# Routed expert tiles in unsplit float32, transfers laid out by head, and the slots between the tiles counted anew

**Profile.** How to read it: one execution, slowest core, us unless ns; L and a number is a source line. 1 busy time by engine, 2 the same in 40 slices (tenths; PEclk the granted TensorE clock), 3 DMA queues, 4 the chain that set the end, 5 groups by cost and what they waited for, 6 DMA issues and landing times. The chain is left out here.

```text
span 455.1 us, 6197 instructions
## 1 busy us (share of the span) xinstructions
PE 315.1 (69%) x1854; PEld 214.8 (47%) x1854; DVE 313.8 (69%) x939; ACT 175.6 (39%) x350; POOL 191.9 (42%) x151
## 2 busy tenths in 40 slices
PE   0796655770660387888995896986744489898882
PEld 0685544650530254455563564553333368444641
DVE  4768899663490598999463766663494986938795
ACT  1313512620100342443662553553330375884810
POOL 2564744682200463654757676683334500000032
PEclk9999869896585598999996999998858598999798
DMA  8946489688863236354352342330500700000011
GB/s 275 268 148 190 108 178 142 129 247 147 175 78 96 77 93 163 91 141 125 94 147 69 83 131 76 108 105 2 185 0 3 242 0 2 0 0 0 0 48 47
DMA packets 45952, 47.91 MB, mean 105 GB/s; under 512 B 4926, under 2 KB 43192, under 8 KB 45497
## 3 DMA queue, kind: packets, MB, share of 16 engines
q1 hardware_dynamic: 43615, 42.12, 37.2%
q0 software_dynamic: 1872, 4.22, 2.8%
q10 hardware_dynamic: 432, 1.18, 0.9%
HBM read 35.44 MB, written 15.87 MB: 113 GB/s over the span
## 5 line engine op out<-in xcount | busy, mean ns | idle before, releaser
L495 POOL TENSOR_TENSOR wl<-wr,wh 128x704 fp32r<-128x704 f32 x23 | 39.5, 1716 | 91.0 <-ACT wh L619 66.8
L1217 PE MATMUL bank<-KS,QS 112*128 112x128 bf16 (+3 forms) x128 | 35.6, 322 | 34.5 <-DVE mx L940 32.6
L702 ACT ACTIVATE PT<-bank 128x512 f32<-128x512 f32 (+1 forms) x88 | 44.8, 558 | 28.4 <-PE bank L1236 28.1
L940 DVE TENSOR_REDUCE mx<-bank 128x1 f32<-128x384 f32 (+3 forms) x88 | 52.1, 635 | 0.8 <-PE bank L1218 0.3
L1556 POOL TENSOR_TENSOR left<-xn,x 128x256 f32<-128x256 f32 x8 | 7.0, 897 | 85.0 <-DVE xn L1783 85.0
L1217 PEld LDWEIGHTS bank<-KS,QS 112*128 112x128 bf16 x128 | 12.8, 101 | 53.6 <-DVE mx L940 49.9
L1235 PE MATMUL bank<-QS,KS 115*128 115x512 bf16 (+3 forms) x128 | 33.1, 321 | 1.5 <-ACT PT L702 1.2
L1853 PE MATMUL lbank<-u,w_ai 128*128 128x512 f32 x72 | 31.3, 593 | 1.9 <-issue 1.9
L912 DVE TENSOR_TENSOR xl<-bank,xh 128x256 fp32r<-128x256 f32 x23 | 9.7, 421 | 31.0 <-ACT xh L632 30.7
L502 POOL TENSOR_TENSOR xl<-wr,xh 88x512 fp32r<-88x512 f32 x23 | 29.8, 1296 | 1.0 <-DVE xh L926 0.7
L518 POOL TENSOR_TENSOR small<-small,mhalf 128x16 f32<-128x16 f32 x8 | 24.4, 3050 | 12.2 <-DVE small L986 12.2
(11 more groups left out here) (292 smaller groups left out, 957.8 us busy)
## 6 DMA issues: line engine op xcount, KB each, us to landing
wr<-w_dram SPq DMA_DIRECT2D x23, 352.0 KB
wr<-in_w_chunks_dram SPq DMA_DIRECT2D x23, 176.0 KB
KS<-parts_dram SPq DMA_DIRECT2D x12, 256.0 KB, 8.7
xs_dram<-x SPq DMA_DIRECT2D x1, 2967.0 KB, 25.9
x<-xs_dram SPq DMA_DIRECT2D x23, 129.0 KB, 2.1
w_dram<-in_w_chunks_dram SPq DMA_DIRECT2D x11, 256.0 KB, 4.7
QS<-yt_dram SPq DMA_DIRECT2D x2, 1024.0 KB, 7.0
parts_dram<-wp SPq DMA_DIRECT2D x12, 128.0 KB
```

What stands on the lines that cost most here:

```text
L495: pool.tensor_tensor(tile_w(wl[:, load % 3]), wr[:, load % 2, 0:WD], tile_w(wh[:, load % 3]).bitcast(F32), ALU.subtract).then_inc(wl_ready, 1)
L702: act.activation(PT[:, k % 8, 0:n], bank[k % 2][:, 0:n], ACT.Exp, scale=float(DH) ** -0.5).then_inc(P_ready, 1)
L940: dve.tensor_reduce(mx[:, b * TB + i, heads[0]:heads[-1] + 1], bank[k % 2][:, 0:len(heads) * n].rearrange("p (h n) -> p h n", n=n), AX.X, ...
L1217: pe.matmul(out, QS[0:R_MAX, b, h, i * P:(i + 1) * P], KS[0:R_MAX, b, h, 0:n], start=True, stop=False)
```

**Starting point.**

| what | value |
|---|---|
| median of 3 runs | 457.42 us |
| profiled execution: its own time / its span | 456.96 us / 455.1 us |
| busy PE / DVE / ACT / POOL over the span | 315.1 / 313.8 / 175.6 / 191.9 us |
| 100 to 150 us: busy PE / DVE / ACT / POOL | 18.03 / 23.13 / 4.75 / 7.47 us |
| 150 to 200 us (pass A): busy PE / DVE | 37.15 / 42.34 us |
| 250 to 300 us (pass B): busy PE / DVE / ACT | 42.03 / 34.97 / 25.23 us |
| layer 1 begins (first piece of the chain of waits) | 351.61 us |
| GpSimd's weight splits, L495 and L502, x23 each | 39.5 and 29.8 us |
| VectorE's split of the gathered rows, L912, x23 | 9.7 us |
| VectorE's maxima of scores, L940, x88 | 52.1 us |
| L1853, 36 float32 products of 512 columns in the code | 72 matmul instructions |

**Computes.**

```python
x = L0_attn_hidden_states                       # (2, 512, 256) float32
xn = _layernorm(x)
# attention: 16 blocks of 32 keys, the best 4 for each query and head
q, k, v = xn @ Wq.T, xn @ Wk.T, xn @ Wv.T; q, k = rope(q), rope(k)
gate = einsum('bshd,bnhd->bhsn', q, block_means(k))
p = softmax(where(selected & causal, q @ k.T * d ** -0.5, -1e30))
s = rms_norm_per_head(p @ v) @ Wo.T
# gate: routed and shared experts
g = silu(einsum('td,edh->teh', x, w_gate)) * einsum('td,edh->teh', x, w_up)
routed = einsum('teh,ehd,te->td', g, w_down, comb)
shared = silu(x @ sw_gate) * (x @ sw_up) @ sw_down
x = x + s * silu(routed + shared)
```

**Patch.** Five things change. (1) Routed tiles are multiplied in float32, with one matmul for each product: the splits of tile weights, gathered rows and hidden rows, and their buffers, go; ScalarE alone copies the rows and hidden rows out of PSUM. (2) Tile weights are loaded straight into four buffers instead of two; two of them lie over the shared expert's weights. (3) `parts_dram` and `bias_dram` are laid out by head, so that their writes run over 128 rows; each of the six stacked blocks of `QS` is a read of its own; the 19 constant rows of `KS` are read as 16 and 3. (4) Slots per step: 4 in the six shared steps, then 3 up to step 19, then 4. (5) `second_choice` comes ahead of the slots of its step, and `add_experts` moves within the last slots.

```diff
+WBUF = 4
+CHUNK_LOADS = [2, 1, 0, 0]
+BLOCKS = [(level, first) for first in range(3) for level in range(3 - first)]
-DVE_STEP = B_SLOT // SLOTS
-B_SLOTS = 3
-BIAS_LOAD = 4
-MAX_LOAD = [7, 13]
+A_SLOTS, B_SLOTS = 3, 4
+DVE_STEP = SHARED + -(-(B_SLOT - SHARED * SLOTS) // A_SLOTS)
+BIAS_LOAD = 5
+MAX_LOAD = [8, 15]
 def first_slot(s):
-    return min(s, DVE_STEP) * SLOTS + max(s - DVE_STEP, 0) * B_SLOTS
+    return (min(s, SHARED) * SLOTS + min(max(s - SHARED, 0), DVE_STEP - SHARED) * A_SLOTS
+            + max(s - DVE_STEP, 0) * B_SLOTS)
...
-        parts_dram = nc.dram_tensor("parts_dram", (B, 2, 3, DH, H, S), BF16, kind="Internal").ap()
-        bias_dram = nc.dram_tensor("bias_dram", (B, NBLK, H, S), BF16, kind="Internal").ap()
+        parts_dram = nc.dram_tensor("parts_dram", (B, 2, 3, H, DH, S), BF16, kind="Internal").ap()
+        bias_dram = nc.dram_tensor("bias_dram", (B, H, NBLK, S), BF16, kind="Internal").ap()
...
             def key_constants(b):
-                sp.dma_start(KS[R_BIAS:R_ALL, b, :, :],
-                             spread(a["c_kconst"][:, b * S:(b + 1) * S], 1, H)).then_inc(kconst_ready[b], 16)
+                for rows in (slice(R_BIAS, R_MAX), slice(R_MAX, R_ALL)):
+                    sp.dma_start(KS[rows, b, :, :],
+                                 spread(a["c_kconst"][rows.start - R_BIAS:rows.stop - R_BIAS, b * S:(b + 1) * S], 1, H)
+                                 ).then_inc(kconst_ready[b], 16)
...
             def load_weights(n):
...
-                sp.wait_ge(wh_ready, load - 1)
-                sp.wait_ge(wl_ready, load - 1)
-                if n >= 2:
-                    sp.wait_ge(whd_ready, n - 1)
-                    sp.wait_ge(wld_ready, n - 1)
+                if n < 2:
+                    sp.wait_ge(wh_ready, SCH - n)
+                    sp.wait_ge(wl_ready, SCH - n)
+                else:
+                    sp.wait_ge(down_done, SHARED + max(n - WBUF + 1, 0))
...
             def stack_parts(b, halves):
...
-                        sp.dma_start(parts_dram[b, which, level, :, half * 8:(half + 1) * 8, :].rearrange("d h t -> h d t"),
+                        sp.dma_start(parts_dram[b, which, level, half * 8:(half + 1) * 8].rearrange("h d t -> (h d) t"),
                                      parts[n % 4][:, level, :]).then_inc(parts_out[n % 4], 16)
...
-                    src = parts_dram[b, which].rearrange("l d h t -> (l d) h t")
-                    row = 0
-                    for first in range(3):
-                        count = 3 - first
-                        rows = slice(row, row + count * DH)
+                    src = [parts_dram[b, which, level].rearrange("h d t -> d h t") for level in range(3)]
+                    for block, (of_q, of_k) in enumerate(BLOCKS):
+                        rows = slice(block * DH, (block + 1) * DH)
                         if which == 0:
-                            sp.dma_start(QS[rows, b, :, :], src[0:count * DH]).then_inc(q_stacked[b], 16)
+                            sp.dma_start(QS[rows, b, :, :], src[of_q]).then_inc(q_stacked[b], 16)
                         else:
-                            for r in range(row, row + count * DH, DH):
-                                sp.dma_start(KS[r:r + DH, b, :, :], src[first * DH:(first + 1) * DH]
-                                             ).then_inc(k_stacked[b], 16)
+                            sp.dma_start(KS[rows, b, :, :], src[of_k]).then_inc(k_stacked[b], 16)
...
             def gate_up(n):
-                w = (SCH + n) % 3
-                pe.wait_ge(wl_ready, SCH + n + 1)
-                pe.wait_ge(xl_ready, 2 * B + n + 1)
+                pe.wait_ge(w_in[n % WBUF], 32 * (n // WBUF + 1) + 16 * CHUNK_LOADS[n % WBUF])
+                pe.wait_ge(xh_ready, 2 * B + n + 1)
...
                 for k in range(KD):
-                    part = slice(k * GU, (k + 1) * GU)
-                    rows = slice(k * P, (k + 1) * P)
-                    ins = split_matmul(pe, bank[3][:, 0:GU], tile_x(xh, n)[:, rows], tile_x(xl, n)[:, rows],
-                                       tile_w(wh[:, w])[:, part], tile_w(wl[:, w])[:, part], k == 0, k == KD - 1)
+                    ins = pe.matmul(bank[3][:, 0:GU], tile_x(n)[:, k * P:(k + 1) * P], tile_w(n)[:, k * GU:(k + 1) * GU],
+                                    start=(k == 0), stop=(k == KD - 1))
...
             def expert_down(n):
-                pe.wait_ge(gTl_ready, n + 1)
-                pe.wait_ge(wld_ready, n + 1)
+                pe.wait_ge(gh_ready, SHARED + n + 1)
...
-                    ins = split_matmul(pe, bank[7][:, 0:D], tile_g(gh, n)[:, rows], tile_g(gl, n)[:, rows],
-                                       down_w(xh, n)[0:EP, part], down_w(xl, n)[0:EP, part], c == 0, c == 1)
+                    ins = pe.matmul(bank[7][:, 0:D], tile_g(n)[:, c * P:(c + 1) * P], down_w(n)[:, c * D:(c + 1) * D],
+                                    start=(c == 0), stop=(c == 1))
```

More of the change, by code:

```diff
@@ L207, in layer0 @@
         wr = m.sb("wr", [P, 2, WT])
-        wh = m.sb("wh", [P, 3, 3, 256], F32R)
-        wl = m.sb("wl", [P, 3, 3, 256], F32R)
         spare = x_out[:, :, :].rearrange("p t d -> p (t d)")
@@ L219, in layer0 @@
         early = Mem(nc, early_ctx)
+        wh = early.sb("wh", [P, SCH, 3, 256], F32R)
+        wl = early.sb("wl", [P, SCH, 3, 256], F32R)
         wp_h = early.sb("wp_h", [P, KD, 776], F32R)
@@ L246, in layer0 @@
         early_ctx.close()
+        wt = m.sb("wt", [P, 2, WT])
+        xt = m.sb("xt", [P, 2, D])
+        gt = m.sb("gt", [EP, 2, 2 * P])
+        oT = m.sb("oT", [P, 512])
+        msT = m.sb("msT", [48, 2, 512], BF16)
+        m.sb("shared_weights_end", [P, 2 * SCH * 3 * 256 - 2 * WT - 4 * 512])
         th = m.sb("th", [P, 512])
@@ L253, in layer0 @@
         PT = m.sb("PT", [P, 8, 512])
-        oT = m.sb("oT", [P, 512])
         y = m.sb("y", [P, T, D])
@@ L257, in layer0 @@
         small = m.sb("small", [P, 3, TB, HG])
-        msT = m.sb("msT", [48, 2, 512], BF16)
         wo_h = m.sb("wo_h", [P, KD, D], F32R)
@@ L293, in layer0 @@
         yt_out = [m.sem(f"yt_out{i}") for i in range(XBUF)]
-        gTl_ready, ty_ready = m.sem("gTl_ready"), m.sem("ty_ready")
-        whd_ready, wld_ready, yt_in = m.sem("whd_ready"), m.sem("wld_ready"), m.sem("yt_in")
-        w_in = [m.sem("w_in0"), m.sem("w_in1")]
+        ty_ready = m.sem("ty_ready")
+        yt_in = m.sem("yt_in")
+        w_in = [m.sem(f"w_in{i}") for i in range(WBUF)]
         wh_ready, wl_ready = m.sem("wh_ready"), m.sem("wl_ready")
@@ L325, in chunk_w, with tile_w, down_w, tile_x @@
             return w.rearrange("p (k n) -> p k n", n=2 * P)
[L327 to L337, removed]
+        w_bufs = [wr[:, 0, :], wr[:, 1, :], wt[:, 0, :], wt[:, 1, :]]
+        def tile_w(n):
+            return w_bufs[n % WBUF][:, 0:WD]
+        def down_w(n):
+            return w_bufs[n % WBUF][0:EP, WD:WT]
+        def tile_x(n):
+            return xt[:, n % 2, :]
+        def tile_g(n):
+            return gt[:, n % 2, :]
         def tile_gb(n):
@@ L374, in load_weights @@
                 first = sp.value_load(expert[0:1, n:n + 1], min_val=0, max_val=(E - 1) * EH)
-                load = SCH + n
-                sp.wait_ge(wh_ready, load - 1)
-                sp.wait_ge(wl_ready, load - 1)
-                if n >= 2:
-                    sp.wait_ge(whd_ready, n - 1)
-                    sp.wait_ge(wld_ready, n - 1)
-                sp.dma_start(wr[:, load % 2, 0:WD].rearrange("p (k j) -> p k j", j=EH),
-                             w_dram[:, :, bass.ds(first, EH)]).then_inc(w_in[load % 2], 16)
+                if n < 2:
[3 more added lines that the diff above has]
+                    sp.wait_ge(down_done, SHARED + max(n - WBUF + 1, 0))
+                sp.dma_start(tile_w(n).rearrange("p (k j) -> p k j", j=EH),
+                             w_dram[:, :, bass.ds(first, EH)]).then_inc(w_in[n % WBUF], 16)
                 rows = a["w_chunks"][0:ECH].rearrange("c p k n -> (c p) k n")
-                sp.dma_start(wr[0:EP, load % 2, WD:WT].rearrange("p (h n) -> p h n", h=2),
+                sp.dma_start(down_w(n).rearrange("p (h n) -> p h n", h=2),
                              rows[bass.ds(first, EH), KD, :].rearrange("(h p) n -> p h n", p=EP)
-                             ).then_inc(w_in[load % 2], 16)
+                             ).then_inc(w_in[n % WBUF], 16)
             def load_rows(n):
@@ L395, in stack_bias @@
                 for f in range(2):
-                    sp.dma_start(bias_dram[b, :, f * 8:(f + 1) * 8, :].rearrange("n h t -> h n t"),
+                    sp.dma_start(bias_dram[b, f * 8:(f + 1) * 8].rearrange("h n t -> (h n) t"),
                                  biasT[:, f, :]).then_inc(bias_out, 16)
                 sp.wait_ge(bias_out, 32 * (b + 1))
-                sp.dma_start(QS[R_BIAS:R_MAX, b, :, :], bias_dram[b]).then_inc(q_stacked[b], 16)
```

(72 more changed lines are left out.)

**Outcome.** The edit saved 7.6% of the run time.

The changed kernel takes 423.0 us (median of 4 runs, 420.38 to 425.81) against 458.08 us before on the same chip: a ratio of 0.9236, 95% interval 0.9166 to 0.9305. Its profiled execution has a span of 424.0 us against 455.1 us, so 31.1 us are to be found in the two traces.

A forecast was written before the change was run, and what follows sets the result against it. Two holes, in which TensorE waits, and two passes were taken to set the pace. The terms -15 -3 +6 -14 summed to -26 us, giving 431 us, 8 times in 10 between 416 and 447.

The forecast's parts named there:

- the hole before tile 0: First hole, 12.75 us waiting for gathered rows: writes over all engines and earlier second choice shorten it by perhaps 3 us.
- pass A: First pass of scores: fourteen tiles instead of ten, VectorE busier but losing about 0.84 us of splits a tile; 6 us longer.
- pass B: Second pass of scores: nine tiles instead of thirteen, down products no longer waiting for VectorE; 14 us shorter, dearer products included.
- 10 us of waits for VectorE: Pass B: down products no longer wait for VectorE, 10 us in three such waits, one of 4.46 us.
- GpSimd's splits were largely hidden: Routed tiles' splits on GpSimd: claimed to be largely hidden, with no term of their own in the sum.
- The hole before tile 2: Second hole, 16.88 us, constants on one engine: reading them in 16 and 3 rows plus two more buffers takes about 15 us off.
- the way to be slower that the prediction named: Second hole becomes a wait for stacked parts; half-clocked TensorE pays dearer products twice, about 20 us: 464 us; slower 0.08.
- The dearer products: TensorE's float32 products of a routed tile: from about 1.66 to 2.11 us by column count, 10 us over 23 tiles.

**Why the prediction was right, and where its steps were off.**

The prediction gave 431 us (416 to 447) by a sum of four terms: -15 (TensorE's idle time, the hole, before tile 2), -3 (the hole before tile 0), +6 (pass A, the first pass of scores), -14 (pass B, the second pass); 423.0 us was measured. The direction and the range held. Between the two traces the terms measured -9.0, +1.6, +3 and -28.5 us. One had the wrong sign, and the one that gained most was taken at half its size. Two came out 10.6 us worse together and two 17 us better, so that the total came out so near is in part luck.

**The main cause is the tiles that are no longer split.** With the same transfers and the same slots, split tiles took 441.68 and 446.88 us and unsplit tiles 423.54 us. In their traces pass B took 109.9 us and 89.8 us, and TensorE's idle time in it was 19.6 us and 2.7 us; with the new slots, too, pass B took 97.6 us split and 81.8 us unsplit. With the old slots, the stretch from the rows of tile 0 to pass B went from 87.1 to 82.2 us as well. The waits that went were TensorE's own, before the tiles' products: 10.0 us for VectorE's split of the hidden rows, 6.7 us that the profile leaves unnamed and that in all five cases end 0.10 us after VectorE's split of the gathered rows, and 1.0 us for GpSimd's split of the weights. So it was VectorE, with the attention's work in its queue, that held TensorE up. That the gain is not weights loaded further ahead is shown by the changed kernel with three weight buffers instead of four, which by the program loads them one step later than the split kernel did: 425.49 us, and a pass B of the same 82 us.

**Pass B, predicted -14 us, measured -28.5 us (110.3 to 81.8 us).** The mechanism was named, the size was not. The prediction counted 10 us of waits for VectorE and left out the 6.8 us that the list of waits gave to "issue", though they stood before the same kind of products and were VectorE's too. It was right that GpSimd's splits were largely hidden (1.0 us). The clock that TensorE was granted in that window rose from 0.92 to 1.00 as its idle time went. Step by step, pass B went from 110.3 to 109.9 us by the new transfers, to 89.8 us by unsplit tiles, and to 81.8 us by the slots (nine tiles in it for thirteen). The last 8.0 us are a shift: with the old slots put back the whole kernel took 423.54 us, the same time. What the slots are worth with split tiles is unclear (441.68 and 446.88 us without, 437.02 to 442.05 us with them).

**The hole before tile 2, predicted -15 us, measured -9.0 us in the trace (16.88 to 7.85 us).** The cause was right and is shown both ways. With the 19 constant rows in one transfer again the hole was 19.10 us, the transfers moved 23 GB/s for part of it, and the kernel took 434.35 us, 11 us more. With the transfers alone in the old kernel the hole fell to 6.15 us. The Trainium skill ("DMA: Bandwidth & Descriptors", "Why a DMA increments its semaphore by 16 and not by 1") states that a transfer is given the largest number of engines up to 16 that divides its slowest dimension on both sides. The trace agrees: 19 rows ran at a share of 0.07, one engine in sixteen. The term was too large because other transfers still had to be done: in the rest of the hole the engines work at a share above 1.0, on the last stacked block of keys until 137.1 us, on the constants until 141.4 us, and on tile 2's own weights until 143.75 us. This is in small the way to be slower that the prediction named, and TensorE did come out of the hole at a clock of 0.50, where the tile's first products took 2.71 us instead of about 1.4 us; but pass B ran at a clock of 1.00. (By its own terms, 15 us and 20 us on top of 431, that case comes to 466 us and not to 464.)

**The hole before tile 0, predicted -3 us, measured +1.6 us. This step failed.** It took the earlier second choice and the wider writes to bring the gathered rows sooner. The second choice waits for the scatter of the first: VectorE's copy for it ran at 87.10 us before, at 87.65 us after, and at 87.09 us with the move undone. Put ahead it held VectorE for 7.27 us, TensorE's first down product behind it for 8.31 us, and GpSimd's scatter of the second choice until 92.42 us (88.18 us before); pass A began at 100.8 us instead of 94.6 us. With that one move undone the kernel took 419.07 us, 3.9 us less, and the rows came at 113.98 us, 2.1 us earlier than before the change. The new transfers by themselves, wider writes included, brought nothing here in the old kernel (116.36 for 116.09 us). So part of the change is a loss.

**Pass A, predicted +6 us from its heavier load of tiles; measured about +3 us.** From the rows of tile 0 to the first score of pass B it went from 98.1 to 92.3 us, -5.8 us, of which the hole is -9.0 us.

**The dearer products, predicted +0.45 us a tile, are about +0.3 us.** In pass B at full clock a tile's gate and up products took 1.21 us split and 1.35 to 1.45 us in float32, its down products 0.98 us and 1.03 to 1.13 us. That price was paid, and the idle time that went outweighs it. The Trainium skill ("FP8 and Floating Point Precision", "TensorE Precision Notes") speaks of four passes for true float32. This case's trace agrees: 512 columns took 0.89 us in float32, close to four times the 0.23 us of one product of the split.

**What to carry to other kernels.**

A product on split operands was cheaper for TensorE than one in float32 (0.70 us against 0.89 us for 512 columns), but its operands come from other engines; where the list of waits shows TensorE idle on their results, the dearer product that waits for fewer of them can win. Where the list says only "issue", look in the timeline for what ended just before. Here one transfer of 19 rows on one engine held up all that was queued behind it, and the row put the wait down to an engine that was only held up itself: look for a window with a small DMA share and nobody busy. Before a piece of work is moved ahead, look at what it waits for itself: if that isn't there earlier, the move only blocks the engine it stands on.

**What the runs showed of the hardware that was not expected.**

- Sixteen times as many pieces cost little. Stacked blocks of `KS` read as 16 KB rows ran at 131 GB/s (122 to 132 us before), as 1 KB pieces at 114 to 120 GB/s (124 to 134 us after). Packets under 2 KB rose from 43192 to 50204.
- One transfer on one engine early in the kernel delayed another: the fill of the row buffer (2967 KB), queued behind the first constants, took 25.9 us from issue to landing before and 15.3 us after; with the constants in one transfer again it took 27.5 us. The first scatter, which waits for it, started at 63.6 us before and after alike.
- Loads that come one tile later can be far dearer than the splits were: with three weight buffers the kernel took 425.49 us, with two 533.31 us, through rows that only stood behind the weights in the same queue (77.9 us of waits in 19 pieces).
